# First table and first gathers in the preparation, edge inputs split piece by piece, first encoder folded into weights

### What is the reference?

```python
# layer 0: tensor product; y0, y1 are the node table "table_tensor", gathered by edge_src
y0, y1 = fctp(x0, x1, node_attr, W_l10, W_l11)        # attr * (x @ W) / sqrt(32)
h = silu(edge_length_embedded @ W_fc1 / sqrt(10))      # [100000, 10] @ [10, 100]
w = h @ W_fc2 / sqrt(100)                              # [100000, 128]
mid0a, mid1b = w1 * y0[src] * ea0, w3 * y1[src] * ea0
mid1a, mid0b = (w2 * y0[src]) * ea1, w4 * dot(y1[src], ea1) / sqrt(3)
agg = segment_sum(concat(mid...), edge_dst) / 4        # then mixed with W_l20, W_l21, W_sc
# layer 3: sage
z = x @ enc_W.T + enc_b
sage(z) = mean(z[src]) @ Wl.T + bl + z @ Wr.T          # four times, batch norm and relu between
```

### What was edited?

The first table's phase and the two small blocks are gone; `prep_phase` does their work. SP issues, behind the 14 loads, `wl1`, `attr_col`, `fc1`, the features in seven chunks, piece 0 of the edge inputs, the other weights, piece 1 and the edge attributes. ScalarE scales `wl1`; TensorE multiplies the features directly, behind the counts; ScalarE empties PSUM with the node attribute as its scale, seven copies a chunk; SP stores the rows. GpSimd clears A and B, waits for the stored table and issues the 16 gathers of the first four groups into `first_rows`; the tensor pass's loop over gathers starts at group 4. VectorE's chain also splits `fc1` and writes the keys straight to their places. Its scratch lies in E, C and a small new tile.

The edge inputs are split in 17 pieces of 120 x 512 (three rounds each). Piece 0 is split in the preparation. The tensor pass splits piece m in the 12 groups before it is used: ScalarE, VectorE, ScalarE, VectorE, at turns 1 to 4. SP stores it at the start of its first round, waits for the store, then loads the round's terms. The number of terms loaded and their layout as the pass sees it are the same.

In the first sage pass the encoder is folded: enc_W and Wr0 are multiplied once, and Wr0 with enc_b gives a bias; the own term then takes x itself, as (x @ enc_W.T + enc_b) @ Wr.T = x @ (Wr enc_W).T + Wr enc_b.

```diff
-def first_table_phase(nc, X, table, rhs, row_scale, clear, weight_terms, edge_in, left, parts, terms, edges_loaded, split_stored):
...
+class EdgePieces:
+    def load(self, sp, m):
+        sp.dma_start(self.left[:, m % 2, :], self.edge_in[m]).then_inc(self.loaded[m % 2], 16)
+    def first_term(self, act, m):
+        act.wait_ge(self.loaded[m % 2], 16 * (m // 2 + 1))
+        if m > 0:
+            act.wait_ge(self.stored, 16 * m)
+        return self.nc.scalar.activation(self.parts[:, 0, :], self.left[:, m % 2, :], ACT.Copy)
+    def rest(self, m):
+        return self.nc.vector.tensor_tensor(self.left[:, m % 2, :], self.left[:, m % 2, :], self.parts[:, 0, :], ALU.subtract)
+    def second_term(self, m):
+        return self.nc.scalar.activation(self.parts[:, 1, :], self.left[:, m % 2, :], ACT.Copy)
+    def third_term(self, m):
+        return self.nc.vector.tensor_tensor(self.parts[:, 2, :], self.left[:, m % 2, :], self.parts[:, 1, :], ALU.subtract)
...
 # tensor_pass, SP
-            for c in range(2):
-                sp.wait_ge(extra["split_stored"][c], 16 * SPLIT // 2)
...
+                m, r = divmod(i, PIECE_ROUNDS)
+                if r == 0 and m > 0:
+                    sp.wait_ge(third_made, m)
+                    pieces.store(sp, m)
+                if r == 0:
+                    sp.wait_ge(pieces.stored, 16 * (m + 1))
+                wide, terms = pieces.round(i)
...
+                if r == 1 and m + 2 < PIECES:
+                    if m > 0:
+                        sp.wait_ge(third_made, m)
+                    pieces.load(sp, m + 2)
 # tensor_pass, GpSimd
-            for q in range(GROUPS):
+            for q in range(RING, GROUPS):
 # tensor_pass, ScalarE
+                m, turn = q // PIECE_GROUPS + 1, q % PIECE_GROUPS
+                if m < PIECES and turn == 1:
+                    pieces.first_term(act, m).then_inc(first_made, 1)
+                if m < PIECES and turn == 3:
+                    act.wait_ge(rest_made, m)
+                    pieces.second_term(m).then_inc(second_made, 1)
 # tensor_pass, VectorE
+                n, turn = q // PIECE_GROUPS + 1, q % PIECE_GROUPS
+                if n < PIECES and turn == 2:
+                    dve.wait_ge(first_made, n)
+                    pieces.rest(n).then_inc(rest_made, 1)
+                if n < PIECES and turn == 4:
+                    dve.wait_ge(second_made, n)
+                    pieces.third_term(n).then_inc(third_made, 1)
 # sage_pass, TensorE
-                    if own["enc"] is not None and i + 1 < BLOCKS:
-                        encode(i + 1)
+            def fold_encoder():
+                enc_rows, enc_bias, _ = fold
+                wr = own["wr"][0]
+                for m in range(len(own["outs"])):
+                    nc.tensor.matmul(folded_ps[:, 1 + m:2 + m], wr[:, m * P:(m + 1) * P], enc_bias, start=True, stop=True)
+                nc.tensor.matmul(folded_ps[:, P:P + width_of_outs], enc_rows, wr, start=True, stop=True).then_inc(encoder_folded, 1)
 # prep_phase
+            for i in range(count - 2):
+                store(i)
+            sp.wait_ge(fc1_split, 4)
+            begin["terms_out"].issue(sp)
+            for i in range(count - 2, count):
+                store(i)
+            sp.wait_ge(third_made, 1)
+            pieces.store(sp, 0)
...
+        @block.gpsimd
+        def _(pool):
+            for region in clear:
+                nc.gpsimd.memset(region, 0.0)
+            for c in range(2):
+                pool.wait_ge(stored[c], 16 * ((count + 1 - c) // 2))
+            pool.wait_ge(loaded, 224)
+            for q in range(RING):
+                for t in range(GROUP_TILES):
+                    at = q * GROUP_TILES + t
+                    nc.gpsimd.indirect_dma_start(
+                        rows[:, q, t, :], None, begin["table"], bass.IndirectOffsetOnAxis(ap=src_idx[:, at:at + 1], axis=0)
+                    ).then_inc(gathers.sems[q], 16)
...
+            for i in range(count):
+                evacuate(i)
+                if i == count - 2:
+                    act.wait_ge(rest_made, 1)
+                    pieces.second_term(0).then_inc(second_made, 1)
```

More of the change, by code:

```diff
@@ L313, in _ @@
                 sp.wait_ge(self.loaded, 16 * len(self.pairs))
-def first_table_phase(nc, X, table, rhs, row_scale, clear, weight_terms, edge_in, left, parts, terms, edges_loaded, split_stored):
[L318 to L413, removed]
-            for c in range(2):
-                sp.wait_ge(stored[c], 16 * ((count + 1 - c) // 2))
@@ L1126, in tensor_pass @@
     with Scope(nc, name) as s:
-        rows = s.sb("rows", [P, RING, GROUP_TILES, width])
+        rows, pieces = extra["rows"], extra["pieces"]
+        first_made, rest_made, second_made, third_made = (s.sem(n) for n in ("first_made", "rest_made", "second_made", "third_made"))
         hot = s.sb("hot", [P, 2, GROUP_TILES, WIN])
@@ L1698, in width_of, with sage_pass @@
     return next(width for width, end in zip(WIDTHS, HOT_CUTS[1:]) if tile < end)
-def sage_pass(nc, gathers, name, table, width, hot_tiles, supers, idx, rel, iota_half, bases, room, aggs, own, inv_count, stats=None, decode=None):
+def sage_pass(nc, gathers, name, table, width, hot_tiles, supers, idx, rel, iota_half, bases, room, aggs, own, inv_count, stats=None, decode=None, fold=None):
     A, G = width // P, GROUP_TILES
@@ L1749, in sage_pass @@
         own_ps = s.ps("own", [P, 512])
-        encoded_ps = s.ps("encoded", [P, 512]) if own["enc"] is not None else None
+        width_of_outs = len(own["outs"]) * P
+        folded_ps = s.ps("folded", [P, 512]) if fold is not None else None
+        bias = own["bias"] if fold is None else fold[2]
         dense_ps = s.ps("dense", [P, A * bank_cols])
@@ L1980, in _ @@
                 keep_decoded()
+            if fold is not None:
+                keep_folded()
             dve.wait_ge(halved, 1)
@@ L2017, in __init__, with prep_phase @@
         self.passes, self.gathers = 0, [0, 0]
[L2020 to L2021 removed]
+def prep_phase(nc, rel, bases, offsets, keys, hot_rel, src_idx, wide_iota, far, inputs, ident, room, reach_room, clear, pieces, begin,
+               gathers, rows):
+    SUB = 7
+    W, count = SUB * P, BLOCKS // SUB
     with Scope(nc, "prep") as s:
+        found = s.sb("found", [P, 2, SUB, P])
+        product = s.ps("product", [P, 2, 1024])
+        scaled, multiplied, evacuated = s.sem("scaled"), s.sem("multiplied"), s.sem("evacuated")
+        x_loaded, stored = [s.sem(f"x_loaded{i}") for i in range(count)], [s.sem(f"stored{c}") for c in range(2)]
+        first_made, rest_made, second_made, third_made = (s.sem(n) for n in ("first_made", "rest_made", "second_made", "third_made"))
+        fc1_left, fc1_split = s.sb("fc1_left", [BASIS, HID]), s.sem("fc1_split")
         dst, base_bc = s.sb("dst", [P, TILES], I32), s.sb("base_bc", [P, GROUPS], I32)
@@ new lines, in _, with store @@
+            begin["weights"].issue(sp)
+            pieces.load(sp, 1)
+            begin["attributes"].issue(sp)
+            def store(i):
+                sp.wait_ge(evacuated, i + 1)
+                sp.dma_start(begin["table"][i * W:(i + 1) * W, :].rearrange("(b p) f -> p b f", p=P), found[:, i % 2, :, :])\
+                    .then_inc(stored[i % 2], 16)
+            for i in range(count - 2):
+                store(i)
+            sp.wait_ge(fc1_split, 4)
+            begin["terms_out"].issue(sp)
@@ L2177, in _ @@
             ins.then_inc(counted, 1)
+            pe.wait_ge(scaled, 1)
+            for i in range(count):
+                c = i % 2
+                if i >= 2:
+                    pe.wait_ge(evacuated, i - 1)
+                pe.wait_ge(x_loaded[i], 16)
+                for b in range(SUB):
+                    at = i * W + b * P
+                    ins = nc.tensor.matmul(product[:, c, b * P:(b + 1) * P], begin["x"][:, at:at + P], begin["table_scale"][0],
+                                           start=True, stop=True)
+                ins.then_inc(multiplied, 1)
             pe.wait_ge(step, prep_steps)
```

249 lines of the change are left out of this document (131 added, 118 removed).

### Where does the old version spend its time?

How to read it: one execution, slowest core, us unless ns; L and a number is a source line. 1 busy time by engine, 2 the same in 40 slices (tenths; PEclk the granted TensorE clock), 3 DMA queues, 4 the chain that set the end, 5 groups by cost and what they waited for, 6 DMA issues and landing times. The chain is left out here.

```text
span 4152.2 us, 70522 instructions
## 1 busy us (share of the span) xinstructions
PE 3219.9 (78%) x23509; PEld 2310.3 (56%) x23621; DVE 2353.6 (57%) x7895; ACT 1233.5 (30%) x2805; POOL 2723.6 (66%) x2731
## 2 busy tenths in 40 slices
PE   2688788788878888755544457996999889997997
PEld 2577676666646565533322244664666666775554
DVE  5688788888845677566667672236233333334223
ACT  1333344444524455344322340003111131112112
POOL 1777777777624777457747756653777667775774
PEclk8799999999989999875555568998999999998998
DMA  5432445666754555313344548982999769996996
GB/s 180 111 82 70 99 100 105 118 122 127 124 145 125 128 140 135 81 41 81 81 93 82 111 90 279 282 256 99 307 301 301 245 234 298 309 300 214 294 291 187
DMA packets 522641, 702.45 MB, mean 169 GB/s; under 512 B 70731, under 2 KB 415858, under 8 KB 521382
## 3 DMA queue, kind: packets, MB, share of 16 engines
q1 hardware_dynamic: 414630, 435.93, 38.5%
q0 software_dynamic: 107648, 261.94, 22.6%
HBM read 579.08 MB, written 118.51 MB: 168 GB/s over the span
## 5 line engine op out<-in xcount | busy, mean ns | idle before, releaser
L1786 POOL DMA_INDIRECT pass_rows<-table_sage,src_idx x1040 | 998.0, 960 | 367.7 <-issue 294.0
L1189 POOL DMA_INDIRECT pass_rows<-table_tensor,src_idx x784 | 775.4, 989 | 279.4 <-issue 231.9
L1845 PE MATMUL pass_dense_ps<-x 128*128 128x512 f16 x3528 | 604.7, 328 | 28.4 <-DMA x<-table_sage 26.9
L2770 POOL DMA_INDIRECT sort_rows<-table_sort,slot_idx x392 | 399.6, 1019 | 171.2 <-issue 116.4
L1845 PE MATMUL pass_dense_ps<-rb 128*128 128x512 f16 x2646 | 466.4, 331 | 31.3 <-DMA rb<-table_sage 27.2
L1845 PEld LDWEIGHTS pass_dense_ps<-x 128*128 128x128 bf16 x3528 | 336.0, 98 | 242.0 <-DMA x<-table_sage 28.7
L1432 POOL DMA_INDIRECT pass_rows<-table_gate,src_idx x314 | 332.5, 1059 | 159.8 <-issue 91.5
L1272 PE MATMUL pass_sums_ps<-pass_hot,pass_prod_a 128*128 128x128 f32 x1568 | 240.2, 301 | 167.0 <-DVE rb L1289 165.7
L1845 PEld LDWEIGHTS pass_dense_ps<-rb 128*128 128x128 bf16 x2646 | 229.2, 98 | 236.5 <-DMA rb<-table_sage 33.0
L1916 DVE TENSOR_TENSOR pass_scaled_sums<-pass_sums_ps,rc 128x52 f32<-128x52 f32 (+16 forms) x316 | 57.2, 222 | 517.8 <-PE pass_sums_ps L1879 480.1
L1272 PEld LDWEIGHTS pass_sums_ps<-pass_hot,pass_prod_a 128*128 128x128 f32 x1568 | 211.2, 208 | 213.2 <-DVE rb L1289 199.7
(11 more groups left out here) (391 smaller groups left out, 6403.0 us busy)
## 6 DMA issues: line engine op xcount, KB each, us to landing
rb<-dense SPq DMA_DIRECT2D x196, 288.0 KB
x<-dense SPq DMA_DIRECT2D x294, 192.0 KB
x<-table_sage SPq DMA_DIRECT2D x294, 192.0 KB
dense<-re SPq DMA_DIRECT2D x10, 3136.0 KB, 24.2
rb<-dense SPq DMA_DIRECT2D x98, 309.5 KB
pass_counts<-dense SPq DMA_DIRECT2D x147, 192.0 KB
rb<-table_sage SPq DMA_DIRECT2D x294, 96.0 KB
dense<-x SPq DMA_DIRECT2D x6, 3136.0 KB, 26.3
```

Source lines behind the costliest of these rows:

```text
L1189: nc.gpsimd.indirect_dma_start(rows[:, h, t, :], None, table, bass.IndirectOffsetOnAxis(ap=idx[:, at:at + 1], axis=0)).then_inc(gathered[h ...
L1786: nc.gpsimd.indirect_dma_start(rows[:, h, t, :], None, table, bass.IndirectOffsetOnAxis(ap=idx[:, at:at + 1], axis=0)).then_inc(gathered[h ...
L1845: ins = nc.tensor.matmul(dense_ps[:, a * bank_cols + at:a * bank_cols + to], table_ring[:, k, from_table:from_table + P], counts_ring[:, k ...
L2770: nc.gpsimd.indirect_dma_start(rows[:, b, j, :], None, table, bass.IndirectOffsetOnAxis(ap=slot_idx[:, at:at + 1], axis=0)).then_inc(gathe ...
```

### How long did it take before?

| | |
|---|---|
| median of 3 runs | 4152.91 us (4146.51 to 4159.01) |
| profiled execution, its span | 4154.11 us, 4152.2 us |
| busy: PE, DVE, ACT, POOL | 3219.9, 2353.6, 1233.5, 2723.6 us |
| preparation and first table | up to 114.69 us |
| tensor pass, gathers | 115.2 to 1166.4 us |
| first sage pass, own terms | 2527.1 to 2794.8 us |

### Did it help?

Run time went down by 1.3%.

The changed kernel takes 4097.1 us (median of 4 runs, 4095.39 to 4103.71), the kernel before 4154.02 (4 runs). The ratio is 0.9868, its interval 0.9852 to 0.9884: 57 us by the medians. The profiled execution took 4103.71 around a span of 4101.8, so the pair of profiles differs by 50.4 us. Of this kernel's 4154, 0.3% is 12.5 us, and the difference is more than four times that.

The account below looks back on a forecast made before the run. GpSimd's stream of gathers in the tensor pass, 1.25 us each, was taken as the bound. 47 (start) - 6 (pieces) + 8 (fold) = 49 us off 4154.11 gave 4105, 4104 by the runs' median; 8 in 10: 4088 to 4130.

Parts of the forecast that it names:

- Table chain: Preparation: first table made behind the count matmuls, two chunks each 6.9 us, last store landing at 51.6 us (44 to 73).
- The second rival: Preparation: table chunks keep the split's 6.8 us pace, last store at 73, 27 us gained in all, 4126; chance 0.07.
- First gathers: Sixteen gathers from 51.7 to 72 us hold the preparation's block; pass opens at 72.3, gather 17 comes 47 us earlier.
- The sign for waits for sums: Tensor pass: GpSimd's waits for sums near 50 us; prediction wrong if they pass 60 us.
- Pieces: Tensor pass: splitting sixteen more pieces takes 20 us of VectorE, of which 6 us is charged; bounds 0 and 20.
- Rival 1: Tensor pass: VectorE pays for every piece, 20 us, so the gain is 35 us, 4118; chance 0.15.
- Rival 4: Tensor pass: ScalarE-VectorE handshakes make it slower; 32 waits at 1.5 us lose all, at 2.5 us 4184; chance 0.04.
- Late edge terms: Tensor pass: SP's store and wait before loading terms, behind dense stores, priced at 0; upper end 8 us, 4112.
- Folded encoder: First sage pass: fold removes 98 matmul records and 49 ScalarE activations, 8 us gained; bounds 0 and 13.
- Rival 3: Sage pass held by its transfers at the old length, or late edge terms cost 8 us: 4112; chance 0.10.
- rival 5: GpSimd isn't the bound and a later wait takes the early start back: about 4150, no measurable change; chance 0.05.
- rival 6: More than forecast: table chain at its lower bound and pieces free, 54 + 13 = 67 us, 4086; chance 0.07.

Follow-up runs that it names:

- the start alone: Changed kernel without the folded encoder, leaving the early start and the pieces; 4111.49 us, ratio 0.9899 to the kernel before.
- the one with slack: Changed kernel with VectorE's rest in turn 3 (was 2), ScalarE's second term 4 (was 3), VectorE's third 6 (was 4); 4124.92 us, ratio 0.9870.

### Why the prediction came true, step by step

**The bound.** Right: the tensor pass ends when the gathers end, and they began earlier. What releases the next phase isn't the last gather itself but the last dense block's store and the load behind it. Those came 46.2 and 47.1 us earlier (store issued at 1105.58 against 1151.77, features' load at 1133.61 against 1180.75), in step with the gathers.

**Table chain.** The order was right, the pace a little faster: first gather at 47.91 (47.8 to 49.8 in the other kernels that gather there), predicted 51.7. Seven copies take 1.91 us, not the 2.55 of the earlier trace rows, and a store lands in 3.0 us (median), not 4.2. The second rival, a chunk each 6.8 us, fell with it: seven stores went out from 27.52 to 44.7.

**First gathers.** The hold of the block by sixteen gathers was predicted as such; its price as an idle stretch, 17 us, was stated and not questioned, and the runs with fewer gathers show that up to 14 us of it could be had. One term was mis-sized: closing the block took 2.5 us from the last gather's end at 68.06 to the first terms at 70.57, not 0.3. The 0.3 came from a block that ended in VectorE's work; behind gathers GpSimd's DRAIN took 2.3 us of the 2.5. This and the table chain's 3.8 us too much nearly cancel: the pass opened at 70.84, predicted 72.3. From first terms to the seventeenth gather it took 14.3 us, predicted 16.1. Part of that is a record ACT_TABLE_LOAD of 1.28 us on ScalarE: before, it stood between TensorE's hidden layer and the silu (121.28, with the silu at 122.58); now it starts with the block at 70.57, while TensorE still waits for its terms, and the silu follows at 74.74. So gather 17 came 50.7 (50.3 on the third chip) earlier, predicted 47: a sum of errors both ways, smaller than its parts.

**The sign for waits for sums.** They were predicted near 50 us and wrong if past 60. The prediction's own terms, 44.9 as before and 16 ahead of gather 17, add up to 61, so the sign was set too low. Measured were 58.7 in the first profile and 61.1 on the third chip, 41.9 and 44 of them behind gather 17; the pass wasn't held more than before.

**Pieces.** Charged 6. Measured 6.5 on the second chip. On the others the stretch from gather 17 to the last gather is 1032.6, 1037.8 and 1035.3 us in three profiles of the changed kernel and 1034.5 with the start alone, against 1030.9 and 1032.1 before, 3.5 us more in the mean and no more than their scatter. The reason given fits: a subtraction costs only where VectorE wouldn't have waited for rows. A stretch of 100 us (768 to 868) was 92.6% busy, and the waits for rows fell. Rival 1 (20 us) is refuted by the kernel without pieces. Rival 4, the slower side, falls as well: VectorE waited 10.2 us for ScalarE's terms, 12 times, and the kernel without these waits was no faster. Whether they were few for the reason given against the rival, that ScalarE's copies stand ahead of the evictions of their turn, wasn't tried.

**Late edge terms.** Priced at 0, and so they were. TensorE waited once at the opening (22.9 us of 23.2). The upper end of 8 us by the order of a ring's descriptors (the Trainium skill, DMA: Bandwidth & Descriptors, section Queues, rings and completion order) didn't show: an issue behind a dense store still stalls SyncE (18.21 us at 1106.04), so this trace doesn't contradict the rule, but the terms were asked for early enough. SyncE waited 64.0 us for the landing of pieces, 16 times, 4.0 in the mean as predicted and 10.0 at most. The kernel that stores earlier cut that to 36.9 us, but from gather 17 to the last it took 1054.2 us, and the one with slack, which stores as the changed kernel does, 1054.6.

**Folded encoder.** Mis-sized: 8 predicted, 10.6, and 11.4 for the pass as a whole on the third chip. The step that was off is the measure. The last sage pass was taken as what a pass without the encoder costs, from one profile. That pass, unchanged in all fourteen, took 255.8 to 261.0 us between its own matmuls, and the 259.7 used lies in the upper half of that; the folded first pass took 255.5 to 258.1 in eleven profiles, the unfolded 267.1 to 267.8 in three. That the last pass still makes its z blocks on ScalarE explains nothing here: TensorE waited for none of them (its waits in the changed kernel's last pass are 3.7 us for table blocks and 2.1 for VectorE). The start of the chain (encode of block 0) went too. That the extra load is hidden was a second assumption of this step; in every profile TensorE waited for the group of loads that it stands in, and what it costs is open.

**Sum.** Predicted 47 - 6 + 8 = 49. Measured by stages on the third chip: 50.3 at gather 17, 2.6 to 3.7 lost to the phases after, 11.4 won in the sage pass, some 58, and 4.7 that the stages with the same code gave on top. By medians the changed kernel was 57 us faster in the first result, 50 on the first chip of the experiments and 59 on the third. The forecast was low by 3.7 us in the start, by up to 2.5 in the pieces and by 3 in the fold. So the mechanism came true part by part; how near the 49 is to the truth, between 50 and 59, is in part the scatter's. Rival 3 has no part left (DMA share 0.94 in the first sage pass, and it became shorter by more than forecast), rival 5 is refuted by the ratio, and rival 6, more than forecast, was right in its direction, in neither of its terms in full.

**Untested.** The block's close was not varied by itself. The trace shows that 2.3 of its 2.5 us are GpSimd's DRAIN; whether that waits for the landing of the last gathers or for something else stays open.

### A version faster than both

One group of gathers in the preparation and the other three in the pass: 0.9845 and 0.9847 of the kernel before in two batches, where the changed kernel had 0.9880 and 0.9866. Any count from 0 to 2 does nearly as well.

### What carries over to other kernels?

Work that is moved ahead of a barrier between blocks isn't free there only because its engine is idle: see what else starts at the barrier, and put there only as much as fits beside the last thing that closes it anyway (here SyncE's loads to 55.9 us, so one group of four gathers and not four groups). Price the close of a block by one that ended in the same kind of work. Extra work on an engine that waits for another is paid from its waits, so price it by stretch: 22 us of subtractions cost 3.5 to 6.5, by single profiles. A like stage elsewhere in the kernel is a measure only as good as its own scatter: here 5 us between profiles, for an effect of 11.

### What did the hardware show that was not expected?

- A block that ends in indirect gathers closes late: GpSimd's DRAIN ended 2.3 us after the record of the last of sixteen gathers (seven profiles) and 1.8 to 2.0 us after the last of four or eight (three). Behind other work of GpSimd it ended within 0.1 us in the changed kernel's trace, behind the gathers of its passes 8.4 to 12.0 us after the last. The preparation before closed in 0.31.
- ScalarE copies 128x128 out of PSUM in 0.27 us when seven stand in a row (1.91), against 0.36 in the output phase, where seven stand in a row too. The copies of the preparation read one operand of a column per block (`attr_col`), those of the output phase two (`out_nm`, `out_rs`); no run varies that alone.
- Chips differ by 0.45% on the same kernel (4158 and 4177 us). On the slower one GpSimd waited longer for sums in the tensor pass (57.4 us in 24 waits with the fold alone, against 44.9 and 42.8 for the same pass on the others).
